# Two load queues, fewer ones products and one operation behind each logarithm in a patch-attention, scan and feed-forward kernel

**Trace summary.** The page is one execution under the profiler, slowest core; times in us unless marked ns, Lnnn a source line. Parts: engine busy times, 40 slices in busy tenths (PEclk is TensorE's granted clock), DMA queues, the critical chain, the costliest instruction groups (busy, mean ns, idle before and its releaser), DMA issues. The chain is left out here.

```text
span 94.0 us, 1736 instructions; the slowest of 8 cores (92.7 to 94.0 us)
## 1 busy us (share of the span) xinstructions
PE 86.0 (91%) x624; PEld 78.3 (83%) x624; DVE 66.9 (71%) x133; ACT 63.1 (67%) x160; POOL 39.0 (42%) x51
## 2 busy tenths in 40 slices
PE   5689989989999999599999999999999989998970
PEld 5589985888799977399999999999899958867940
DVE  0000257864529639999998979799999994999980
ACT  5000213865257769879999999999999999267030
POOL 6000420200502009577397877878795700223400
PEclk9999999999999999999999999999999999999998
DMA  1969999998000001768910000000000000000002
GB/s 39 172 143 214 255 211 234 179 237 239 21 0 0 7 1 13 138 147 142 374 41 0 0 0 0 0 0 0 7 3 0 0 0 0 0 0 7 0 0 63
DMA packets 3422, 6.79 MB, mean 72 GB/s; under 512 B 484, under 2 KB 2390, under 8 KB 3318
## 3 DMA queue, kind: packets, MB, share of 16 engines
q1 hardware_dynamic: 3414, 6.69, 31.1%
HBM read 6.52 MB, written 0.16 MB: 71 GB/s over the span
## 5 line engine op out<-in xcount | busy, mean ns | idle before, releaser
L355 PE MATMUL PS<-ones 128*128 128x128 f32 x142 | 21.7, 300 | 1.0 <-DVE ones L853 1.0
L355 PEld LDWEIGHTS PS<-ones 128*128 128x128 f32 x142 | 19.4, 209 | 2.1 <-DVE ones L853 1.0
L314 POOL TENSOR_TENSOR out_ring<-out_ring,c_rows 128x1152 f32<-128x1152 f32 x6 | 15.8, 2628 | 6.1 <-DVE out_ring L1060 6.1
L532 PE MATMUL PS<-out_ring,eighth 128*128 128x192 f32 x96 | 17.5, 330 | 0.6 <-DVE out_ring L1052 0.4
L772 ACT ACTIVATE guard_ring<-later,Ahalf 128x192 f32<-128x192 f32 x48 | 17.4, 439 | 0.0
L532 PEld LDWEIGHTS PS<-out_ring,eighth 128*128 128x128 f32 x96 | 15.4, 190 | 1.5 <-DVE out_ring L1052 1.0
L1026 DVE TENSOR_TENSOR_SCAN PS<-decay_ring,PS 128x1152 f32<-128x1152 f32 x5 | 12.8, 2561 | 1.7 <-PE PS L355 1.6
L758 ACT ACTIVATE decay_ring<-delta_pad,Aneg 128x190 f32<-128x190 f32 x36 | 13.0, 438 | 0.0
L355 PE MATMUL PS<-patch_sb,duT 96*128 96x192 f32 (+2 forms) x80 | 11.8, 300 | 0.0
L355 PEld LDWEIGHTS PS<-patch_sb,duT 96*128 96x128 f32 x80 | 11.5, 191 | 0.0
L511 PE MATMUL PS<-ones 128*128 128x128 f32 x86 | 10.4, 275 | 0.0
(11 more groups left out here) (171 smaller groups left out, 142.2 us busy)
## 6 DMA issues: line engine op xcount, KB each, us to landing
patch_sb<-in_patches_dram SPq DMA_DIRECT2D x6, 160.0 KB, 5.5
raw_or_gate<-in_f_in_dram SPq DMA_DIRECT2D x1, 768.0 KB, 10.6
c_rows<-c_by_pair SPq DMA_DIRECT2D x1, 768.0 KB, 7.8
w_in_sb<-in_w_in_dram SPq DMA_DIRECT2D x1, 576.0 KB, 14.4
w_mix_sb<-in_w_mix_dram SPq DMA_DIRECT2D x1, 432.0 KB
f_out_raw<-in_f_out_dram SPq DMA_DIRECT2D x1, 384.0 KB, 12.3
b_rows<-b_by_pair SPq DMA_DIRECT2D x2, 192.0 KB, 5.2
c_rows<-c_by_pair SPq DMA_DIRECT2D x2, 192.0 KB, 4.8
```

The lines of the kernel that those rows point to most:

```text
L314: P.tensor_tensor(w, w, c_rows[:, p, :].unsqueeze(1).broadcast_to([128, CT, 2 * T]), ALU.mult).then_inc(sem("c_pool"), 1)
L355: return pe.matmul(o_, l_, r_, start=start, stop=stop)
L532: ins = pe.matmul(y_ps[m], eighth[:, :], out_ring[:, p % RING, m, :, s, :], start=False, stop=(p, s) == (PAIRS - 1, 1), skip_group_check=True)
```

**Timings so far.**

- median of 3 runs: 95.82 us (95.25 to 95.86)
- profiled execution, its own time: 95.89 us
- its span, slowest core (core 3): 94.0 us, the other cores 92.7 to 93.2
- mean granted TensorE clock of that core: 0.997
- PE busy: 86.0 us (91%)
- DVE busy: 66.9 us (71%)
- ACT busy: 63.1 us (67%)
- POOL busy: 39.0 us (42%)
- HBM read: 6.52 MB

**Task.**

```python
def _L0_tok_ref(x, conv_w, conv_b, wq, bq, wk, bk, wv, bv, wo, bo):
    t = conv(x, conv_w, stride 16) + conv_b            # 64 image tokens of 192
    q, k, v = (t @ w.T + b, in 12 heads of 16)
    attn = softmax(q k.T * 16 ** -0.5)
    return (attn @ v) @ wo.T + bo
def _L0_attn_ref(x, W_in, conv_w, conv_b, W_x, W_dt, b_dt, A_log, D_param, W_out):
    xi, res = split(x @ W_in)                          # 384 each
    xc = silu(causal_conv4(xi) + conv_b)
    delta, Bm, Cm = split(xc @ W_x, [48, 64])
    delta = softplus(delta @ W_dt + b_dt)
    y = selective_scan(xc, delta, -exp(A_log), Bm, Cm, D_param)   # 16 states, along 96 tokens
    return (y * silu(res)) @ W_out
def _L0_ffn_ref(x, w_in, g_in, w_out, g_out):
    up, gate = split(bitlinear(x, w_in, g_in))         # 512 each
    return bitlinear(silu(gate) * up, w_out, g_out)    # rmsnorm, 8-bit activations, ternary weights
h = concat([tok(x), txt])                              # 64 image + 32 text tokens
h = h + attn(layernorm(h))
return h + ffn(layernorm(h))
```

**Modification.** ScalarE issues w_k, the last 80 columns of the constants and w_q at its start, while SyncE keeps the identity (the first 128 columns, behind the patches) and all other loads. Both key projections come ahead of both query projections. Fewer ones products are issued in most places, one more at the very start and one fewer wait in front of the x projection. In the softplus, max(x, 0) + 1 is made ahead of the exponential, one operation subtracts it in the rounding step, and the addition behind the logarithm falls away; the last tile's rest is taken by VectorE in place of GpSimd. GpSimd starts its diagonal tiles once du is there. The y sums move to two banks, and the first two are gated when they are whole. ScalarE rounds f_out and scales g_half earlier, and the last pair waits by VectorE's own count.

```diff
 KT = 6
-WARM_BEFORE = (0, 0, 3, 2, 2, 0)
+WARM_BEFORE = (0, 0, 2, 1, 0, 0)
 DI, CT = 384, 3
...
 UP = TOP / Q_EPS
-WARM_UP = 6
+WARM_UP = 7
...
         dt_ps = [bank(m)[:, 0:T] for m in range(CT)]
-        y_all = PS[:, T:T + CT * 320].rearrange("p (m c) -> p m c", m=CT)[:, :, 0:T].rearrange("p m (b l) -> p m b l", b=NB)
-        y_ps = [PS[:, T + 320 * m:T + 320 * m + T] for m in range(CT)]
+        y_pair = bank(0)[:, 0:2 * T].rearrange("p (m b l) -> p m b l", m=2, b=NB)
+        y_ps = [bank(0)[:, 0:T], bank(0)[:, T:2 * T], bank(1)[:, 0:T]]
+        y_last = y_ps[2].rearrange("p (b l) -> p b l", b=NB)
         spare = bank(1)[:, T:T + 128]
...
                 load("patches%d" % k, patch_sb[:, k], patches[k])
-            load("const", const_sb[:, :], consts)
-            load("w_qk", w_qk_sb[:, :, :, :], w_qk)
+            load("ident", ident, consts[:, 0:128])
             load("txt", h[0:NX, 1, :], txt)
...
-            for m in range(CT):
+            for m in range(CT - 1):
                 c = slice(T * m, T * (m + 1))
...
+            pool.wait_ge(sem("du_ready"), 1)
             times_ident(2)
...
             pe.wait_ge(sem("tT_ready"), 2)
-            pe.wait_ge(sem("ld_w_qk"), 16)
+            pe.wait_ge(sem("ld_w_k"), 16)
             project(wk_sb, 0, k_ps, "k_ps")
+            project(wk_sb, 1, k_ps, "k_ps")
+            pe.wait_ge(sem("ld_w_q"), 16)
             project(wq_sb, 0, q_ps, "q_ps")
-            project(wk_sb, 1, k_ps, "k_ps")
             project(wq_sb, 1, q_ps, "q_ps")
             scores(0)
-            keep_warm(2, bank(7))
             scores(1)
...
+            pe.wait_ge(sem("ld_ident"), 16)
             for m in range(2):
...
-            keep_warm(5, bank(3))
+            keep_warm(2, bank(3))
             for m in range(2):
...
                     ins.then_inc(sem(name), 1)
-            keep_warm(4, bank(6))
-            pe.wait_ge(sem("tap0"), KW - 1)
             keep_warm(3, bank(6))
...
                 mm(dt_ps[m], w_dt_sb[:, 128 * m:128 * (m + 1)], xdbc[0:RANK + 1, :], True, True).then_inc(sem("dt_ps"), 1)
-            for b in range(NB):
-                ins = pe.transpose(bT_ps[:, b, :], xdbc[64:F, L * b:L * (b + 1)], ident[64:F, 64:F])
-            ins.then_inc(sem("bT_ps"), 1)
+                if m == 0:
+                    for b in range(NB):
+                        ins = pe.transpose(bT_ps[:, b, :], xdbc[64:F, L * b:L * (b + 1)], ident[64:F, 64:F])
+                    ins.then_inc(sem("bT_ps"), 1)
...
                 pe.wait_ge(sem("delta_ready"), m + 1)
-                pe.matmul(y_ps[m], diagD[:, m, :], u[:, m].rearrange("p b l -> p (b l)"), start=m < 2, stop=False,
+                pe.matmul(y_ps[m], diagD[:, m, :], u[:, m].rearrange("p b l -> p (b l)"), start=m != 1, stop=False,
                           skip_group_check=True)
...
             turn_du()
-            stay_warm(5)
+            stay_warm(3)
             pe.wait_ge(sem("later_ready"), 1)
-            stay_warm(7)
+            stay_warm(3)
             pe.wait_ge(sem("in_ready"), 1)
-            stay_warm(8)
+            stay_warm(4)
             pe.wait_ge(sem("guard_ready"), 1)
-            stay_warm(8)
+            stay_warm(4)
             pe.wait_ge(sem("scanned"), 1)
-            stay_warm(7)
+            stay_warm(3)
             pe.wait_ge(sem("duT_ready"), 1)
...
                     product_b(p + 2)
-                elif p + 2 in GPSIMD_B:
-                    stay_warm(2)
-                else:
+                elif p + 2 == PAIRS:
                     pe.wait_ge(sem("h_image"), 1)
...
                 accumulate(p)
-                if p < 2:
-                    stay_warm(2)
             accumulate(PAIRS - 1)
...
                 for m in range(CT):
-                    pe.wait_ge(sem("yg_ready"), m + 1 if i == 0 else CT + 2)
+                    if i == 0:
+                        pe.wait_ge(sem("yg_ready"), m + 1)
+                    else:
+                        pe.wait_ge(sem("yg_text"), 4)
                     ins = mm(out_ps[i], yg[i][:, m, :], w_out_sb[:, m, :], False, m == CT - 1)
...
+            act.dma_start(wk_sb, w_qk[:, 1]).then_inc(sem("ld_w_k"), 16)
+            act.dma_start(const_sb[:, 128:208], consts[:, 128:208]).then_inc(sem("ld_const"), 16)
+            act.dma_start(wq_sb, w_qk[:, 0]).then_inc(sem("ld_w_q"), 16)
             act.wait_ge(sem("a_log_ready"), 1)
...
             abs_sums(2)
+            act.wait_ge(sem("wsum_ps"), 1)
+            A.activation(wsum_all[:, :], wsum_ps, ACT.Copy).then_inc(sem("wsum_copied"), 1)
             act.wait_ge(sem("turned1"), 1)
...
                          bank(7)[0:F, 0:2 * NX].rearrange("p (m b l) -> p (m b) l", m=2, b=NB), ACT.Copy).then_inc(sem("xnT_text"), 1)
-            act.wait_ge(sem("wsum_ps"), 1)
-            A.activation(wsum_all[:, :], wsum_ps, ACT.Copy).then_inc(sem("wsum_copied"), 1)
             act.wait_ge(sem("turned0"), 1)
...
+            act.wait_ge(sem("wscale_ready"), 1)
+            A.activation(f_out_tmp[:, :], f_out_raw[:, :], ACT.Copy, scale=wscale[:, 1:2], bias=MAGIC).then_inc(sem("f_out_rounded"), 1)
...
             A.preload_act_table_set("natural_log_exp_and_others")
+            act.wait_ge(sem("ld_rows"), 48)
+            A.activation(g_half[:, :], g_half[:, :], ACT.Copy, scale=UP).then_inc(sem("gains_up"), 1)
...
             abs_delta(0)
+            exp_delta(0)
             abs_delta(1)
-            exp_delta(0)
             abs_delta(2)
...
                 dve.wait_ge(sem("dve_chain"), chain[0])
+            def mark(ins):
+                chain[0] += 1
+                ins.then_inc(sem("dve_chain"), 1)
+                return chain[0]
+            def marked(count):
+                dve.wait_ge(sem("dve_chain"), count)
...
+            def one_and_top(m):
+                dve.wait_ge(sem("abs_dt"), m + 1)
+                return mark(V.tensor_scalar(part(top, m), dt_ps[m], 0.0, 1.0, ALU.max, ALU.add))
             def round_exp(m):
...
                 dve.wait_ge(sem("exp_dt"), m + 1)
-                V.tensor_scalar(part(rounded, m), part(exp_dt, m), 1.0, -1.0, ALU.add, ALU.add).then_inc(sem("rounded"), 1)
-            def add_top(m):
-                dve.wait_ge(sem("rest_ready"), m + 1)
-                V.scalar_tensor_tensor(part(rest, m), dt_ps[m], 0.0, part(rest, m), ALU.max, ALU.add).then_inc(sem("top_added"), 1)
+                marked(tops[m])
+                V.scalar_tensor_tensor(part(rounded, m), part(exp_dt, m), 1.0, part(top, m), ALU.add, ALU.subtract
+                                       ).then_inc(sem("rounded"), 1)
+            def last_rest():
+                dve.wait_ge(sem("rounded"), CT)
+                return mark(V.tensor_tensor(part(rest, 2), part(exp_dt, 2), part(rounded, 2), ALU.subtract))
...
-                dve.wait_ge(sem("top_added"), m + 1)
                 dve.wait_ge(sem("ln_dt"), m + 1)
+                if m == CT - 1:
+                    marked(rest_last)
+                else:
+                    dve.wait_ge(sem("rest_ready"), m + 1)
                 V.tensor_tensor(columns(delta, m), part(ln_dt, m), part(rest, m), ALU.add).then_inc(sem("delta_ready"), 1)
-            round_exp(0)
             dve.wait_ge(sem("bT_ps"), 1)
             V.tensor_copy(bT[:, :, :], bT_ps).then_inc(sem("bT_ready"), 1)
+            tops = [one_and_top(0), one_and_top(1)]
+            round_exp(0)
+            tops.append(one_and_top(2))
             round_exp(1)
             round_exp(2)
-            add_top(0)
+            rest_last = last_rest()
             sum_delta(0)
-            add_top(1)
             sum_delta(1)
-            add_top(2)
             sum_delta(2)
...
-            for m in range(CT):
-                dve.wait_ge(sem("y_whole"), 1 if m == 0 else CT)
-                V.tensor_tensor(yg[0][:, m, :].rearrange("p (b l) -> p b l", b=NB), tokens(y_all[:, m], 0),
-                                tokens(sres[:, m], 0), ALU.mult).then_inc(sem("yg_ready"), 1)
-            for part in range(2):
-                V.tensor_tensor(yg[1][:, :, NX * part:NX * (part + 1)].rearrange("p m (b l) -> p m b l", b=NB), tokens(y_all, 1),
-                                tokens(sres[:, :, :, :], 1), ALU.mult).then_inc(sem("yg_ready"), 1)
+            def gate_image(m, y):
+                V.tensor_tensor(yg[0][:, m, :].rearrange("p (b l) -> p b l", b=NB), tokens(y, 0), tokens(sres[:, m], 0), ALU.mult
+                                ).then_inc(sem("yg_ready"), 1)
+            def gate_text(low, high, y):
+                for part in range(2):
+                    V.tensor_tensor(yg[1][:, low:high, NX * part:NX * (part + 1)].rearrange("p m (b l) -> p m b l", b=NB),
+                                    tokens(y, 1), tokens(sres[:, low:high], 1), ALU.mult).then_inc(sem("yg_text"), 1)
+            dve.wait_ge(sem("y_whole"), 2)
+            gate_image(0, y_pair[:, 0])
+            gate_image(1, y_pair[:, 1])
+            gate_text(0, 2, y_pair)
```

(35 more changed lines are left out.)

**Forecast.** Bound: one chain across engines before the scan, VectorE inside it, with TensorE at full clock. Terms: +0.5 - 3.2 = -2.7 us from 95.8, giving 93.1 us, range 91.8 to 95.0.

**After the run.** The edit saved 3.5% of the run time.

The changed kernel takes 92.43 us in the median of 4 runs, the kernel before 95.79. The ratio is 0.9645, with a 95% interval from 0.9577 to 0.9712: 3.4 us faster by the medians. One of the four runs, 97.14 us, was in a slow state, with the cores of one die at a granted clock of 0.84 to 0.87; the medians in this document count every run, and the ratios leave such runs out. The profiled execution took 91.90 us, with spans of 88.6 to 90.1 us (92.7 to 94.0 before).

The account below looks back on a forecast made before the run.

Parts of the forecast that it names:

- The start: Start to the projections: later patches, partly offset by a shrinking 1.2 us from patch products to projections; +0.5 us.
- the sharing of the DMA engines delays the patches: At the start: 328 KB sharing the DMA engines with 960 KB of patches delays the last patch by less than 1.6 us.
- The waits up to x_dbl: Fewer ones ahead of second scores, turns of ao and x projection: -0.4, -0.6 and -0.75 us.
- that of the x projection: Ahead of the x projection: fourteen ones took 1.73 us, six are left; -0.75 us.
- VectorE's gates of z: At the x projection: these gates bound the gain from fewer ones, put at -0.75 us.
- The softplus: Behind the logarithm: 0.34 us top additions leave the chain to the last sum, replacements cost VectorE time before; -0.75 us.
- the strongest counter-case of the forecast: Half the ones gone around 40 to 48 us, patches late: clock falls, products double, 97.5 us; slower given 0.08.
- The scan: Ahead of the third scan: seventy ones ran until 48.2 and made it wait 0.45 us; -0.45 us.
- VectorE sets the pace inside the scan: Inside the scan: VectorE is the pace, so waits removed from the chain come off the end if TensorE's clock stays full.
- The end: Behind the last y: one gate is left in place of two in 0.49 us; -0.25 us.

**Why the prediction was right in its time and wrong in three of its terms.**

The forecast was 93.1 us (91.8 to 95.0) and the time is 92.43. The main cause of the gain is the ones products that were taken out: with their new counts alone put into the kernel before, and without the one wait that stood among them, it took 92.39 us in place of 95.93 (ratio 0.9625, 0.9586 to 0.9663), and the whole change has 0.9645 (0.9577 to 0.9712). They stood in TensorE's list ahead of work that was ready or soon would be, and the engine takes its list in order. The rest of the change came to about nothing: beside the kernel with fewer ones alone it gained 0.60 us between x_dbl (the result of the x projection) and the first scan, and lost 0.25 us up to the first projections and 0.12 from there to x_dbl.

**The start, forecast as 0.5 us lost, gained 0.45** (10.96 to 10.51 us, median of the cores). The step "the sharing of the DMA engines delays the patches" was right: with all loads on SyncE's queue again the patches landed 4.4 us after their issue in place of 5.4 (medians of the eight cores), the projections began at 10.06 us in place of 10.51, and the kernel took 91.11 us. The Trainium skill fits this (DMA: Bandwidth & Descriptors, "Issuing engines are not separate DMA queues"): loads of two issuing engines end up on the same 16 DMA engines and interleave, and a second issuer saves only the time of issuing; this case's landing times agree. What the term left out was a gain beside it: with fewer ones and nothing else the projections began at 10.26 us, not 10.96, and with the old ones put back into the front of the changed kernel at 11.33, not 10.51. With fewer ones alone most cores still waited for w_qk there, so why the loads were there sooner stays open; each start is that of one profiled execution, and starts with the same loads and the same ones ahead of them differ by 0.6 us between kernels.

**The waits up to x_dbl, forecast as 1.75 us, were right in their mechanism and 0.35 too large.** This path went from 20.60 to 19.20 us. With the old ones put back there it took 20.73, with the new ones alone 19.08. The mis-sized term is that of the x projection, 0.75 us: from the first product with w_in to x_dbl the path went from 6.72 to 6.21 us, a gain of 0.51. What bounds it is not, as forecast, VectorE's gates of z: VectorE is done with them and still waits 0.31 us for the x products (0.82 before), which are now held by u itself (TensorE waits 0.18 us for it).

**The softplus, forecast as 0.75 us by three top additions that leave the chain behind the logarithm, is a step that failed.** From x_dbl to the end of the last sum of delta it took 5.52 us before and 5.43 after: 0.09 us. The additions were moved on the same engine, which also took over the last tile's rest (0.63 us), and VectorE's list, not the logarithm, decides when the last sum ends; the last logarithm was done at 34.46 us and the sums began at 35.28. With the old form put back the stretch to the first scan was 0.27 us longer, part of it by ScalarE's old order, and the kernel took 92.22 us, no more than with the new one.

The stretch to the first scan did become 0.60 us shorter, but most of that by du, 0.76 us in place of 1.27, since GpSimd's two diagonal tiles wait until it is done. With that wait taken out the tiles ran beside the three sums, which then took 2.15 us in place of 0.88; TensorE stood idle, its granted clock fell to 0.50 for two us on the slowest core, and the kernel took 95.25 us. The Trainium skill's SBUF page (SBUF — State Buffer, "Who interferes with whom") says that a VectorE instruction with two inputs in SBUF contends with a GpSimd instruction that reads SBUF; the sums (2.15 us in place of 0.88) and du (1.27 in place of 0.76) agree, and the top addition, with one input in PSUM, kept its 0.34 us beside GpSimd.

So the strongest counter-case of the forecast, a falling clock, was near. But the number of ones did not decide it. It fell without GpSimd's wait: with the ones cut alone on two cores of the profiled execution, to 0.50 and 0.54 where TensorE had waited 0.31 and 0.71 us, and with the wait alone taken out of the changed kernel on seven, where TensorE had waited 1.19 us for the first sum. With the wait, and with the old ones put back in front of or inside the scan or not, it held in most runs; the last section has the counts. Why it fell on some cores and not on others with the same waits stays open.

**The scan, forecast as 0.45 us, gave 1.22.** The forecast began with "VectorE sets the pace inside the scan" and counted one wait; this step failed too. TensorE set the pace for three pairs: products of 2.20 us, sums of 1.95 and two ones of 0.44 made 4.59 us a pair, where VectorE needs 3.93, and the scans waited 0.45, 0.57 and 0.58 us. With the old ones put back these waits returned to the hundredth and the stretch took 29.35 us on every core, as before. Counted from the start of one scan to the next, 1.84 us more than 3.93 a pair were lost before and 0.62 are lost now, as ScalarE, with 4.1 to 4.2 us a pair for decays and guards, holds the later scans: three of them start 4.03, 4.20 and 4.17 us after the one before, and two wait by the profile for ScalarE.

**The end, forecast as 0.25 us, gave 0.15**, from the start of the last scan to the end of the kernel on the slowest core; only the traces of before and after stand behind that.

The terms erred to both sides: those for the start and the scan fell short by 0.95 and 0.77 us, those for x_dbl, the softplus and its surroundings, and the end were too large by 0.35, 0.15 and 0.1. The forecast sum was 2.7 us; the stages add up to 3.8, and the medians of the times differ by 3.4. That the sum came as near as it did is in part luck: the softplus term was made good by a wait of GpSimd that the forecast did not count.

**What to carry to other kernels.**

Products that only keep TensorE busy cost what they delay: nothing where the engine would wait anyway, and here 3.5 us in all where work behind them was ready. Compare the start of the work behind each group with the end of what it needs, and add up TensorE's list for one round of the loop before calling another engine the pace. Moving an operation ahead of a result on the same engine gained 0.09 us here, as that engine's list was full from the rounding to the sums. When two engines' operations run beside each other, look which of them grew, before taking either one's duration as its own. And read the granted clock of every core in every run: it can fall for a reason other than the products that were taken out.

**What the runs showed of the hardware that was not expected.**

- GpSimd's two tiles lengthened VectorE's sums and du, which have both inputs in SBUF: 0.51 us on du before (and 0.24 on the last sum, 0.60 in place of 0.36), 1.27 us on the three sums without the wait. Beside the scan that makes `later`, also with two inputs in SBUF, it was GpSimd that paid: 2.60 us in place of 1.84, while the scan kept 1.35.
- With about half the ones gone ahead of the scan the granted clock stayed full on all eight cores of the changed kernel's profiled execution (0.998 or more). Whether some core's mean was 0.985 or less went with GpSimd's wait for du and not with the count of ones: 17 of 24 recorded runs of the kernel before, with all its ones, had such a core, all 4 of that kernel with fewer ones, and all 10 of the changed kernel without the wait, but only 3 of the 22 runs (that of 97.14 us among them) of the five kernels with the wait, whatever their ones. TensorE's two waits for delta and du came to 1.02 us or more in the profiles of the first three kernels, to 0.56 or less in the others; the core that waited 1.19 us and kept 0.999 shows that this alone does not decide it.
- A second queue brought its own loads in 4.5 us and made the first queue's patches about 1.0 us slower (5.4 us to landing in place of 4.4, medians of the cores).
